# Post-norm layer with attention and routed experts: banks and place of the tile transpose in the expert loop

**Profile.** How to read it: one execution, slowest core, us unless ns; L and a number is a source line. 1 busy time by engine, 2 the same in 40 slices (tenths; PEclk the granted TensorE clock), 3 DMA queues, 4 the chain that set the end, 5 groups by cost and what they waited for, 6 DMA issues and landing times.

```text
span 448.6 us, 9410 instructions
## 1 busy us (share of the span) xinstructions
PE 402.6 (90%) x2814; PEld 336.4 (75%) x2814; DVE 310.2 (69%) x1091; ACT 214.3 (48%) x386; POOL 275.7 (61%) x543
## 2 busy tenths in 40 slices
PE   4999998989999899999989999998899889999700
PEld 3787877777787778878777787876767779999600
DVE  7885879576857856565798556779548887776443
ACT  2464446455464544537434453654355445555304
POOL 4199476675675579767467966847825477444513
PEclk9999999999999999999999999999999999999955
DMA  8900455453920000000000013010220023210153
GB/s 268 324 20 1 151 172 182 163 195 131 298 74 0 2 19 13 20 0 2 2 6 14 21 64 92 0 49 14 71 53 26 27 78 103 77 51 31 41 187 94
DMA packets 30591, 35.22 MB, mean 79 GB/s; under 512 B 3008, under 2 KB 20704, under 8 KB 30544
## 3 DMA queue, kind: packets, MB, share of 16 engines
q1 hardware_dynamic: 26640, 27.83, 20.1%
q0 software_dynamic: 2272, 4.71, 3.1%
q10 hardware_dynamic: 1632, 2.10, 1.5%
HBM read 18.66 MB, written 15.96 MB: 77 GB/s over the span
## 4 chain that ended last, share of the span: by engine, by line
PE 69%; DVE 11%; POOL 7%; issue 6%; DMA 3%; ACT 2%; DVEq 1%; POOLq 0%; SPq 0%; ACTq 0%
PE ps_o L1182 8%; PE ps_sT L1169 7%; PE ps_sT L1129 7%; PE ps_sT L1130 7%; PE ps_sT L1128 6%; PE ps_rows L1144 6%; PE ps_sT L1359 6%; PE ps_t L1128 3%; PE ps_t L1129 2%; PE ps_t L1130 2%; PE ps_rows L1128 2%; DVE row_scratch L768 2%; PE ps_rows L1130 2%; PE ps_rows L1129 2%; POOL diag L495 2%
## 5 line engine op out<-in xcount | busy, mean ns | idle before, releaser
L768 DVE CUSTOM_DVE_ANT_0 row_scratch<-ps_rows,causal_row 128x256 bf16<-128x256 f32 (+3 forms) x256 | 110.3, 486 | 53.8 <-PE ps_rows L1144 52.9
L627 ACT ACTIVATE p<-ps_sT,p_bias 128x512 f32<-128x512 f32 x64 | 44.0, 687 | 111.9 <-PE ps_sT L1169 111.9
L478 POOL TENSOR_SCALAR_AFFINE_SELECT p<-p 128x256 f32<-128x256 f32 x128 | 51.3, 425 | 53.9 <-ACT p L628 53.1
L1129 PE MATMUL ps_sT<-t_lo,xt_hi 128*128 128x512 f32 (+3 forms) x256 | 82.0, 320 | 0.0
L1130 PE MATMUL ps_sT<-t_hi,xt_lo 128*128 128x512 f32 (+3 forms) x256 | 82.0, 320 | 0.0
L1128 PE MATMUL ps_sT<-t_hi,xt_hi 128*128 128x512 f32 (+3 forms) x256 | 81.3, 318 | 0.2 <-ACT p L627 0.2
L1169 PE MATMUL ps_sT<-diag,onesr 128*128 128x512 f32 (+1 forms) x192 | 72.3, 376 | 3.7 <-POOL diag L496 3.6
L495 POOL TENSOR_TENSOR diag<-ident,shift 128x512 fp32r<-128x512 f32 x64 | 67.1, 1048 | 5.0
L759 DVE SCALAR_TENSOR_TENSOR t_lo<-ps_t,t_bias,t_hi 128x512 fp32r<-128x512 f32 x64 | 47.8, 747 | 29.9 <-ACT t_hi L621 29.9
L621 ACT ACTIVATE t_hi<-ps_t,t_bias 128x512 fp32r<-128x512 f32 x64 | 44.0, 688 | 37.2 <-PE ps_t L1130 37.1
L628 ACT ACTIVATE p<-ps_sT,p_bias 128x768 f32<-128x768 f32 x64 | 57.2, 894 | 0.0
(11 more groups left out here) (247 smaller groups left out, 723.5 us busy)
## 6 DMA issues: line engine op xcount, KB each, us to landing
slots<-z_lo SPq DMA_DIRECT2D x8, 1048.0 KB
z_in<-slots SPq DMA_DIRECT2D x39, 65.5 KB, 1.9
w_raw<-in_w1T SPq DMA_DIRECT2D x8, 256.0 KB, 2.8
w_rows<-in_w SPq DMA_DIRECT2D x8, 256.0 KB, 3.1
w_s<-in_w2T SPq DMA_DIRECT2D x8, 256.0 KB, 5.7
b_b<-hidden_biases SPq DMA_DIRECT2D x4, 512.0 KB, 3.7
slots<-z_hi SPq DMA_DIRECT2D x8, 196.5 KB
wkT<-in_wkT SPq DMA_DIRECT2D x4, 258.0 KB, 6.5
```

The lines of the kernel that those rows point to most:

```text
L478: ins = pool.affine_select(out=view, in_=view, compare_op=ALU.is_ge, fill=0.0, base=0, pattern=[[0, 2], [1, P]], channel_multiplier=-1)
L768: ins = dve.tensor_tensor_reduce(row_scratch[:, bk, at:at + n], ps_rows[:, bk, at:at + n], causal_row[:, N - n:N], 1.0, 2 * MASKED, ALU.ad ...
L1129: pe.matmul(dst, lhs[0], rhs[1], start=False, stop=False)
```

**Old kernel.**

| what | value |
|---|---|
| median of 3 runs | 450.6 us (450.04 to 451.18) |
| profiled execution, its own time | 450.34 us |
| its span | 448.6 us |
| TensorE busy (PE), weight loads (PEld) | 402.6 us (90%), 336.4 us (75%) |
| VectorE busy (DVE) | 310.2 us (69%) |
| ScalarE busy (ACT) | 214.3 us (48%) |
| GpSimd busy (POOL) | 275.7 us (61%) |
| granted TensorE clock, mean | 0.975 |
| low part of a transposed tile, L1003, from 340 to 432 us | 33 times, mean 289 ns |
| layer two, L1359, eight products | 0.89 us on the chain that ended last |

**Computes.**

```python
x = L0_attn_x
x = _layernorm(x + _L0_attn_ref(x, ...), axis=-1)
x = _layernorm(x + _L0_ffn_ref(x, ...), axis=-1)

def _L0_ffn_ref(x, ...):
    logits = _ln(xf, router_ln_scale, router_ln_bias) @ router_w.T + router_b
    probs = jax.nn.softmax(logits, axis=-1)
    topw, topi = jax.lax.top_k(probs, 2)
    topw = topw / jnp.sum(topw, axis=-1, keepdims=True)
    ...
    def expert(ls, lb, W1, B1, W2, B2):
        h = jax.nn.gelu(_ln(xf, ls, lb) @ W1.T + B1, approximate=False)
        return h @ W2.T + B2
```

**Patch.** Before, all transposed tiles use bank 6 and layer one's transposed rows use banks 2 and 3 in turn. Now layer one's rows use bank 2 alone, and even tiles from 4 on are transposed into bank 3. TensorE transposes tile k+3 between layer one of tile k+1 and layer two of tile k-2, and VectorE makes its low part before the routing work that is marked "h", not after it.

```diff
-        hT_bank = [banks[2], banks[3]]
+        hT_bank = banks[2]
...
-        zT_bank, late_bank = banks[6], banks[7]
+        late_bank = banks[7]
+
+        def zT_bank(k):
+
+            return banks[3] if k >= 4 and k % 2 == 0 else banks[6]
...
@@ scalar
-                act.activation(zT_s[0][:, k % 3, :], zT_bank[:, 0:P], ACT.Copy).then_inc(s_zthi, 1)
+                act.activation(zT_s[0][:, k % 3, :], zT_bank(k)[:, 0:P], ACT.Copy).then_inc(s_zthi, 1)
...
-                act.activation(hT[:, k % 3, :], hT_bank[k % 2], ACT.Gelu).then_inc(s_g, 1)
+                act.activation(hT[:, k % 3, :], hT_bank, ACT.Gelu).then_inc(s_g, 1)
...
@@ vector
                 if k + 1 < NK:
                     add_hidden_bias(k + 1, experts[k + 1])
-                late(k, "h")
                 if k + 3 < NK:
                     tileT_lo(k + 3)
+                late(k, "h")
...
@@ tensor, tile_transpose
-                wait(pe, s_ztlo, k)
+                if k == 4:
+                    pe.wait_ge(s_exp, G)
+                else:
+                    wait(pe, s_ztlo, k if k < 4 else k - 1)
...
@@ tensor, transpose_hidden
-                wait(pe, s_g, k - 1)
-                if k == 1:
-                    pe.wait_ge(s_exp, G)
+                wait(pe, s_g, k)
...
@@ tensor, the loop
                 late(k, "L1")
+                if 0 < k < NK - 3:
+                    tile_transpose(k + 3)
                 if k >= 2:
                     second_layer(k - 2, experts[k - 2])
                 if k + 2 < NK:
                     experts.append(expert_of_tile(k + 2))
-                if 0 < k < NK - 3:
-                    tile_transpose(k + 3)
                 transpose_hidden(k)
```

More of the change, by code:

```diff
@@ L1002, in tileT_lo @@
                 dve.wait_ge(s_zthi, k + 1)
-                dve.tensor_tensor(zT_s[1][:, k % 3, :], zT_bank[:, 0:P], zT_s[0][:, k % 3, :].bitcast(f32), ALU.subtract).then_inc(s_ztlo, 1)
+                dve.tensor_tensor(zT_s[1][:, k % 3, :], zT_bank(k)[:, 0:P], zT_s[0][:, k % 3, :].bitcast(f32), ALU.subtract).then_inc(s_ztlo, 1)
             link(dve.memset(used[:], 0.0))
@@ L1291, in tile_transpose @@
                 pe.wait_ge(s_zin[k % NZ], 16 * (k // NZ) + 16)
-                wait(pe, s_ztlo, k)
+                if k == 4:
+                    pe.wait_ge(s_exp, G)
+                else:
+                    wait(pe, s_ztlo, k if k < 4 else k - 1)
                 if k == 0:
                     pe.wait_ge(s_tlo, G)
-                pe.transpose(zT_bank[:, 0:P], z_in[:, k % NZ, 0:D], ident[:]).then_inc(s_zt, 1)
+                pe.transpose(zT_bank(k)[:, 0:P], z_in[:, k % NZ, 0:D], ident[:]).then_inc(s_zt, 1)
             def value_job(i, bk):
@@ L1364, in transpose_hidden @@
                 pe.wait_ge(s_hpre, k + 1)
-                wait(pe, s_g, k - 1)
-                if k == 1:
-                    pe.wait_ge(s_exp, G)
+                wait(pe, s_g, k)
                 for c in range(HC):
-                    ins = pe.transpose(hT_bank[k % 2][:, c * P:(c + 1) * P], h_pre[:, k % 2, c * P:(c + 1) * P], ident[:])
+                    ins = pe.transpose(hT_bank[:, c * P:(c + 1) * P], h_pre[:, k % 2, c * P:(c + 1) * P], ident[:])
                 ins.then_inc(s_hT, 1)
```

**Forecast.** The tile loop runs first at VectorE's pace, then TensorE's, with the gain limited by the chain to tile 16's fetch. 450.6 - 0.2 + 0.7 = 451.1 us; predicted 451.0 us, range 449.6 to 452.0 us.

**After the run.** Change in run time: +0.71%.

| | before | after |
|---|---|---|
| median, measured side by side | 450.39 us (11 runs) | 453.51 us (11 runs) |
| ratio | | 1.0071 (95% interval 1.0043 to 1.0099) |
| profiled execution, its own time | 450.34 us | 453.54 us |
| its span | 448.6 us | 451.5 us |

The kernel became 3.1 us slower. Runs of the changed kernel spread from 452.4 to 457.2 us, those of the kernel before from 449.9 to 452.8 us.

The account below looks back on a forecast made before the run.

Parts of the forecast that it names:

- the chain and its members: Last batch's routing result, scatters, fetch of tile 16, its transpose: the gain meets this chain, which itself gets longer.
- the steady loop and the single bank: Later tiles at 2.14 us with no TensorE wait, and one bank for layer one's rows: nothing forecast for either.
- the 0.9 us that the prediction gave it: Single bank of layer one's rows: the Gelu that frees it ends about 0.9 us before the next transposes.
- the longer routing: VectorE, last batch: split waits about 0.4 us before the logits step, one more split of 0.29 us; 0.7 us added.
- it can free only about 0.2 us: Tile 16's transpose, moved ahead of layer two: a gain of about 0.2 us, the most the landing allows.
- the slack of 1.1 us: Tile 16 lands at about 367.0, only 1.1 us before its transpose at 368.09.
- layer two's 0.89 us: TensorE's layer two, which the transpose of tile 16 now stands ahead of: 0.89 us.
- the time from the last scatter to the fetch: Eighth scatter out at 361.84, fetch of tile 16 at 365.13; no change in this interval was forecast.
- the 1.4 us that the two banks would bring: Tiles 4 to 13: about 1.4 us back of TensorE's 3.4 us waiting for the transposed tile's low part.
- the way to 449.2 us: If tile 16's fetch isn't what ends last, the 1.4 us stay; faster by over 0.3% had chance 0.17.

Follow-up runs that it names:

- second profile: The changed kernel run once more without further edits, beside the kernel before (450.30 us): 453.13 us, ratio 1.0075 (1.0057 to 1.0093).

**Why the prediction was wrong.**

**Main cause.** The changed kernel is slower because the end hangs on the fetch of tile 16. Tiles from 16 on may be fetched only when the last batch's rows are scattered (the gate), and TensorE runs in program order, so everything behind tile 16's transpose waits for that fetch too. With the gate opened for tiles 16 to 18, which then compute wrong rows, the changed kernel took 451.04 us beside 450.51 us for the kernel before; with the gate in place it took 453.13 us beside 450.30 us. So the gate carries about 2.3 of the 2.8 us (2.83 less 0.53); what the other 0.5 us are is open. The prediction had this chain, but let it grow by 0.5 us, a gain of 0.2 us at the transpose and a loss of 0.7 us in the routing. In the traces it grew by 2.1 to 2.4 us.

**The intervals.** The untouched attention varies from run to run: the norm of the last batch on VectorE started 0.7 us later in one profile of the changed kernel and 0.9 us earlier in the other. So the chain is counted from that norm. It starts, in the kernel before and in the two profiles of the changed one, at

```profile
339.27 1.11 DVE L877 TENSOR_SCALAR z_lo<-xs,mv,rstd_z 128x128 f32<-128x128 f32 x4
...
339.93 1.11 DVE L881 TENSOR_SCALAR z_lo<-xs,mv,rstd_z 128x128 f32<-128x128 f32 x4
...
338.38 1.11 DVE L881 TENSOR_SCALAR z_lo<-xs,mv,rstd_z 128x128 f32<-128x128 f32 x4
```

and in the kernel before it ends with layer one of tile 15, the second of these lines; the first is layer one of tile 14:

```profile
366.42 0.48 PE L1128 MATMUL ps_rows<-w_hi,zT_hi 128*128 x1
...
368.56 0.48 PE L1128 MATMUL ps_rows<-w_hi,zT_hi 128*128 x1
```

In us:

| from, to | before | changed, first profile | changed, second profile |
|---|---|---|---|
| norm to last routing result | 12.45 | 13.45 | 13.31 |
| to the last scatter's issue | 10.12 | 9.92 | 9.93 |
| to the fetch's issue | 3.29 | 4.33 | 4.82 |
| to tile 16's transpose | 2.96 | 1.93 | 1.81 |
| to layer one of tile 15 | 0.47 | 1.79 | 1.79 |
| sum | 29.29 | 31.42 | 31.66 |

The sum grows by 2.1 to 2.4 us. From there to the end of the span the kernel before took 80.0 us and the changed one 80.2 and 80.2 us.

**Right: the chain and its members.** The prediction named the routing, the eight scatters, the fetch of tile 16 and the order behind its transpose. It also said that the steady loop and the single bank cost nothing. The tile time stayed at 2.14 us (2.13 after), and with only the banks changed the kernel took 450.37 us beside 450.51 us. The Gelu that has to free the single bank ended 0.79 us before the next transposes in the kernel before (369.55 to 370.34), a little less than the 0.9 us that the prediction gave it.

**Nearly right: the longer routing.** Estimated at 0.7 us, it is 1.00 us in the first profile (13.45 less 12.45) and 0.86 us in the second (13.31 less 12.45). With VectorE's order alone undone (the routing ahead of the split again) the kernel took 451.64 us, a ratio of 1.0030 in place of 1.0075; in its trace the way from scatter to fetch was short again too, so this is not the price of the routing alone.

**Wrong: "it can free only about 0.2 us".** This step set the slack of 1.1 us, by which tile 16 had landed ahead of its transpose, against layer two's 0.89 us. The slack was right: the changed kernel used up 1.03 to 1.15 us of it (2.96 less 1.93 or 1.81). The 0.89 us were too small. Between the transpose and layer one of tile 15 there are 1.79 us in place of 0.47, which is 1.32 us more, because layer two's products start 0.19 us after the transpose and the four transposes of layer one's rows wait behind them. In the steady loop those four start 0.89 us after the first product; here they start 1.22 us after it (369.75 to 370.97):

```profile
370.97 0.63 PE L1374 MATMUL ps_rows<-ident,h_pre 128*128 128x128 f32 x4
```

So the place and the slack together cost 0.2 to 0.3 us instead of bringing 0.2. The slack is there with either place: with the tile transpose behind layer two again from round 11 on, and nothing else undone, the transpose followed the fetch's issue by 1.84 us, layer one of tile 15 followed the transpose by 0.52 us, and the kernel took 451.42 us in place of 453.13.

TensorE does this because a matmul that waits holds up those behind it. The Trainium skill, "PSUM — Partial Sum Buffer", section "Engine vs sequencer instructions", says that matmuls start and complete in program order. The trace agrees: layer two of tile 11 starts at 369.75 us, 0.19 us after the transpose that waited 1.34 us for its fetch.

**Missed, and the largest error: the time from the last scatter to the fetch.** The prediction kept the 3.29 us of the kernel before, so this term stood at nothing. The changed kernel had 4.33 and 4.82 us, 1.0 to 1.5 us more. No single part of the change sorts the traces: it was 4.52 us with only the banks changed, 3.29 us with VectorE's order undone, and 4.71 us with the transpose behind layer two again from round 11 on. What lengthens it is open (see the last section). Nor is its price alone known, as no run changed it by itself. The run traced with only the banks changed waited 0.70 us for the late fetch, but it took 452.15 us beside that kernel's median of 450.37, so it does not show whether the middle run waited too.

**Wrong: the 1.4 us that the two banks would bring.** The waits for the split did go, but the routing work on VectorE stayed, and in the first profile TensorE then waited for the gated sum ahead of layer two (1.2 us) and for the bias sum (0.6 us). Layer one of tile 14, ahead of any effect of the fetch, started 27.15 us after the norm in the kernel before (366.42 less 339.27) and 27.20 us in the changed one's second profile (365.58 less 338.38). Nothing was won there, so the way to 449.2 us that the prediction kept open did not exist either: with the gate open the changed kernel is not faster than the kernel before.

**The sum.** -0.2 + 0.7 = 0.5 us was forecast. Measured in the second profile: 0.86 - 0.19 for routing and scatters, 1.53 for scatter to fetch, 1.32 - 1.15 for the place less the slack, together 2.37 us. That is close to the distance of the runs at a high granted clock, 2.3 us; the rest of the 3.1 us goes together with a lower granted clock (last section).

**What to carry to other kernels.**

Before work is moved ahead of a fixed program order, look at what the moved instruction waits for at its rarest and latest, here one fetch out of 39: everything behind it waits too, and a slack that hid that fetch can be used up by the move itself. An engine that waits for a busy neighbour need not gain when one of those waits is removed; here the next one took its place. A chain with slack is better forecast with a spread of its DMA times than with the one value of one trace; here that value moved by up to 1.5 us.

**What the runs showed of the hardware.**

**The last scatter's landing came in two lengths.** From the issue of the last scatter to its landing it was 2.4 us in three traces (the kernel before, the same with the gate open, the changed kernel with VectorE's order undone) and 3.5 to 4.0 us in five (both profiles of the changed kernel, changed with the gate open, only the banks changed, the transpose behind layer two again from round 11 on). In the five, one transfer of the instruction queue (0.02 MB) ran while the scatter was in flight; in the three it came after the landing. The queue's share in 0.2 us of the changed kernel's second profile, from 362.8 us on, 1.2 us after the scatter's issue:

```profile
q8 instruction: 1, 0.02, 50.2%
```

And the landing times of its last two scatters, issued at 360.36 and 361.62 us:

```profile
DMA to landing us min/median/max: 2.3/3.1/4.0
```

Eight traces agree, and the fourth scatter, which had a transfer of 8 KB of another instruction queue in flight in all eight, took 2.9 to 3.4 us to land. But no run moved such a transfer alone, so the link is not shown to be the cause.

The Trainium skill, "DMA: Bandwidth & Descriptors", section "Anatomy of one DMA — SWDGE (gpsimd) path", puts a fixed cost of about 2 us on a DMA and most of it into the confirmation of the last write. The 2.3 to 2.4 us of the short landings agree with that; the 3.5 to 4.0 us do not follow from it.

**TensorE's clock fell to half in some traces.** Windows of the changed kernel's first profile, 343 to 348 us (each engine's busy time with its count, then granted clock, DMA share, GB/s):

```profile
343.00:344.00 1.00, 1.00 (x8) 1.00 (x9) 0.35 (x1) 0.10 (x1) 0.69 (x2) 0.72 0.18 61
344.00:345.00 1.00, 1.00 (x7) 1.00 (x6) 0.76 (x4) 0.56 (x2) 0.55 (x1) 0.50 0.02 4
345.00:346.00 1.00, 1.00 (x6) 1.00 (x6) 0.93 (x4) 0.00 (x0) 0.00 (x0) 0.50 0.20 66
346.00:347.00 1.00, 1.00 (x6) 0.86 (x5) 0.80 (x4) 0.54 (x1) 0.29 (x1) 0.58 0.00 0
347.00:348.00 1.00, 1.00 (x10) 0.91 (x9) 0.82 (x4) 0.55 (x3) 0.91 (x3) 1.00 0.00 0
```

The granted clock was 0.50, which is 1.2 GHz, from about 343.4 to 346.9 us. TensorE had stood still for 1.18 us up to 341.18 and had worked from there to the fall. The same wait of 1.18 us stands in the second profile (up to 339.64) with no dip behind it. The same dip is in the traces with only the banks changed and with VectorE's order undone, and in none of the five others. The Trainium skill, "TensorE: Matmul & The Clock Gate", section "What's actually happening", says that the halved clock is the default and activity lifts it. The falls here stand behind a wait, which agrees, but the same wait without a fall shows that the wait alone does not decide it.

The dip is not the main cause of the 3 us. The changed kernel's second profile has none, its clock is 1.00 from 340 to 370 us, and its execution still took 452.2 us; the routing took 13.31 us there and 13.45 us with the dip. The runs say the same. At a mean granted clock of 0.975 or more the changed kernel took 452.2 to 453.5 us in eight runs (median 452.6) and the kernel before 449.3 to 451.4 us in 43 (median 450.3), 2.3 us apart. The changed kernel's other nine runs, at 0.969 to 0.974, took 453.1 to 457.2 us. It had such a lower clock in 9 of 17 runs and the kernel before in 5 of the 48 whose clock is on record, so part of the 3.1 us of the medians goes together with it. Why the changed kernel gets it more often is open.
